# Layer 1 of a four-layer GNN: one column of gathered rows per block is fetched by SP and ScalarE instead of GpSimd

## The edit

In layer 1, GpSimd gathers 51 columns of each block instead of 52. The last column's 128 row numbers are loaded by SP as one line into partition 0 (a new tile of 128 integers for each of the two buffers). SP then takes rows 0 to 63 and ScalarE rows 64 to 127: for each row the engine loads the row number from the tile into a register and issues a plain DMA of 32 floats from the table in DRAM, at that row, to the row's partition. SP does this after the store of the block two before, ScalarE after its write of zeros. VectorE waits for the 51 gathers and for all 128 plain DMAs. SP and ScalarE also wait once for the whole table to be stored.

```diff
+        l1_line = [take(P, dt=I32) for _ in range(2)]
...
+        def fetch_lines(engine, s, parts):
+
+            for p in parts:
+                node = engine.value_load(l1_line[s][0:1, p:p + 1])
+                engine.dma_start(l1_rows[s][p:p + 1, T - 1, :], tab[1][bass.ds(node, 1), :]).then_inc(L1["rows_fetched"][s], 16)
...
-                           L["idx_loaded"][s], L["gathered"][s], turn * (16 * T))
+                           L["idx_loaded"][s], L["gathered"][s], turn * (16 * (T - 1 if L is L1 else T)))
...
+            def fetch_rows(b, s, turn):
+
+                fetch_lines(sp, s, range(0, P // 2))
+
+            def line_load(b, s):
+
+                load_edges(sp, is_unsorted, l1_line[s][0:1, :], "src", lambda ap: by_edge(ap)[:, bass.ds(b * T + T - 1, 1), 0]
+                           .rearrange("p k -> k p"), L1["line_loaded"][s])
...
                 with sp.Fori(1, NPAIR) as i:
                     for s in range(2):
                         loads(2 * i + s, s, i)
+                        if rows:
+                            sp.wait_ge(L1["line_loaded"][s], i * 16 + 16)
                         store_sums(sp, L, n, sums_bufs, 2 * i + s - 2, s)
+                        if rows:
+                            rows(2 * i + s, s, i)
...
-                for t in range(T):
+                for t in range(T - 1 if n == 1 else T):
                     gather(rows[s][:, t, :], tab[n], idx[s][:, t:t + 1], L["gathered"][s])
...
             with act.Fori(1, NPAIR) as i:
                 for s in range(2):
                     bring_near(L1, i, s, l1_w)
+                    act.wait_ge(L1["line_loaded"][s], i * 16 + 16)
                     act.dma_start(fill2_rows[:, bass.ds((2 * i + s) * ZCH, ZCH)], l1_zero).then_inc(L1["target_zeroed"], 16)
+                    fetch_lines(act, s, range(P // 2, P))
...
-                    v.wait_ge(L1["gathered"][s], i * (16 * T) + 16 * T)
+                    v.wait_ge(L1["gathered"][s], i * (16 * (T - 1)) + 16 * (T - 1))
+                    v.wait_ge(L1["rows_fetched"][s], i * (16 * P) + 16 * P)
```

More of the change, by code:

```diff
@@ L306, in build @@
                            "scale_ready")
-        L1 = layer_sems(1, "target_zeroed", "edge_loaded near_ready")
+        L1 = layer_sems(1, "target_zeroed", "edge_loaded near_ready line_loaded rows_fetched")
         L2 = layer_sems(2, "target_scattered row_fetched target_loaded target_used logits_ready dst_loaded diags_ready "
@@ L440, in _, with edge_blocks @@
                 return finish()
-            def edge_blocks(L, idx, edge, name, sums_bufs, n, more=None):
+            def fetch_rows(b, s, turn):
[3 more added lines that the diff above has]
+                           .rearrange("p k -> k p"), L1["line_loaded"][s])
+            def edge_blocks(L, idx, edge, name, sums_bufs, n, more=None, rows=None):
                 def loads(b, s, turn):
@@ L453, in edge_blocks @@
                     loads(s, s, 0)
+                    if rows:
+                        sp.wait_ge(L1["line_loaded"][s], 16)
+                        rows(s, s, 0)
                 with sp.Fori(1, NPAIR) as i:
@@ L462, in _ @@
             store_table(1)
-            edge_blocks(L1, l1_idx, [w.unsqueeze(2) for w in l1_w], "edge_weight", l1_sums, 1)
+            sp.wait_ge(S["table_stored"], TABLES_STORED[1])
+            edge_blocks(L1, l1_idx, [w.unsqueeze(2) for w in l1_w], "edge_weight", l1_sums, 1,
+                        line_load, fetch_rows)
             if stop == 2:
@@ L755, in bring_near @@
                 last.then_inc(L["near_ready"][s], 1)
+            act.wait_ge(S["table_stored"], TABLES_STORED[1])
             for s in range(2):
                 bring_near(L1, 0, s, l1_w)
+                act.wait_ge(L1["line_loaded"][s], 16)
                 act.dma_start(fill2_rows[:, s * ZCH:(s + 1) * ZCH], l1_zero).then_inc(L1["target_zeroed"], 16)
+                fetch_lines(act, s, range(P // 2, P))
             with act.Fori(1, NPAIR) as i:
```

## The computation

```python
    def _L1_gnn_ref(x, a, e):
        src = a[0]
        tgt = a[1]
        msgs = x[src] * e[:, None]
        out = jax.ops.segment_sum(msgs, tgt, num_segments=x.shape[0])
        return out
    ...
    h = jnp.maximum(_layernorm(x, axis=-1), 0.0)
    x = x + _L1_gnn_ref(h, edge_index, edge_weight)
```

## Baseline

| | before |
|---|---|
| time, median | 10280.2 us |
| the profiled execution: its time / its span | 10262.19 / 10260.4 us |
| GpSimd (POOL) busy | 7449.3 us, 73% |
| VectorE (DVE) busy | 5453.1 us, 53% |
| TensorE matmul (PE) busy | 2033.9 us, 20% |
| ScalarE (ACT) busy | 797.2 us, 8% |
| from 3000 to 4000 us (layer 1): GpSimd busy | 379.06 and 379.19 us of each 500 |
| the same, VectorE busy | 67.66 and 77.31 us of each 500 |
| the same, ScalarE busy | 2.46 and 2.81 us of each 500 |
| the same, share of the 16 DMA engines | 0.19 and 0.20 |

### One profiled run, no edit

How to read it: one execution, slowest core, us unless ns; L and a number is a source line. 1 busy time by engine, 2 the same in 40 slices (tenths; PEclk the granted TensorE clock), 3 DMA queues, 4 the chain that set the end, 5 groups by cost and what they waited for, 6 DMA issues and landing times. The chain is left out here.

```text
span 10260.4 us, 49825 instructions
## 1 busy us (share of the span) xinstructions
PE 2033.9 (20%) x9240; PEld 913.5 (9%) x9240; DVE 5453.1 (53%) x10335; ACT 797.2 (8%) x1238; POOL 7449.3 (73%) x7519
## 2 busy tenths in 40 slices
PE   3300000000000000002000000000005777777773
PEld 2200000000000000002000000000004222222221
DVE  9803411112111111112566666668983999999994
ACT  0000000000000000000000000000442111111110
POOL 6877777776777777777777777774766777777774
PEclk9999999999999999996555555555555555555555
DMA  1341211111111111112333333332331111121111
GB/s 29 12 19 30 48 29 29 26 28 39 54 54 54 54 54 50 49 45 60 92 99 96 103 106 106 106 106 73 151 127 26 38 41 35 40 41 37 38 41 25
DMA packets 410121, 586.82 MB, mean 57 GB/s; under 512 B 224134, under 2 KB 344129, under 8 KB 389334
## 3 DMA queue, kind: packets, MB, share of 16 engines
q0 software_dynamic: 232160, 148.47, 10.4%
q1 hardware_dynamic: 118086, 354.04, 10.1%
q10 hardware_dynamic: 59824, 83.85, 3.2%
HBM read 348.70 MB, written 237.17 MB: 57 GB/s over the span
## 5 line engine op out<-in xcount | busy, mean ns | idle before, releaser
L554 POOL DMA_INDIRECT arena<-tab,arena x4992 | 4812.8, 964 | 1517.3 <-issue 1515.2
L554 POOL DMA_INDIRECT arena<-tab_src,arena x1664 | 1615.2, 971 | 502.3 <-issue 502.3
L937 PE MATMUL bank<-w_mlp,arena 64*128 64x256 f32 x3328 | 1019.3, 711 | 0.0
L1225 DVE TENSOR_TENSOR arena<-arena,bank 128x1664 f32<-128x1664 f32 x32 | 60.4, 1888 | 1774.2 <-DMA arena<-tab,arena 1774.2
L1253 DVE TENSOR_TENSOR_SCAN arena<-bank,arena 128x52 f32<-128x52 f32 x2048 | 482.6, 306 | 385.4 <-DMA arena<-fill 374.0
L867 PE MATMUL bank<-arena,from_left 128*128 128x32 f32 x6 | 1.9, 411 | 2829.2 <-DVE arena L986 2232.0
L1156 DVE TENSOR_TENSOR arena<-arena 128x52 f32 x32 | 8.0, 251 | 997.4 <-DMA arena<-tab,arena 994.7
L1453 DVE TENSOR_TENSOR arena<-bank,arena 128x256 f32<-128x256 f32 x1248 | 535.0, 482 | 0.0
L813 ACT ACTIVATE arena<-bank,w_mlp 64x256 f32<-64x256 f32 x832 | 389.7, 468 | 1790.9 <-PE bank L920 1780.4
L1461 DVE TENSOR_REDUCE arena<-arena 128x128 f32<-128x1024 f32 x416 | 502.0, 1207 | 0.0
L554 POOL DMA_INDIRECT fetched<-sums,node_idx_sb x392 | 379.2, 967 | 123.9 <-issue 118.2
(11 more groups left out here) (241 smaller groups left out, 4879.3 us busy)
## 6 DMA issues: line engine op xcount, KB each, us to landing
arena<-tab,arena POOLq DMA_INDIRECT x4992, 2.4
sums<-arena SPq DMA_DIRECT2D x96, 832.0 KB, 3.6
fill<-arena ACTq DMA_DIRECT2D x32, 1664.0 KB, 6.6
arena<-in_edge_attr SPq DMA_DIRECT2D x32, 1664.0 KB, 6.8
arena<-fill SPq DMA_DIRECT2D x32, 1664.0 KB, 7.9
message_logits<-arena SPq DMA_DIRECT2D x32, 1664.0 KB, 11.7
arena<-message_logits SPq DMA_DIRECT2D x32, 1664.0 KB, 7.5
sums<-arena ACTq DMA_DIRECT2D x32, 884.0 KB, 3.6
```

The costliest lines, as they stand in the source:

```text
L554: pool.indirect_dma_start(out=to, out_offset=None, in_=table, in_offset=bass.IndirectOffsetOnAxis(ap=idx, axis=0)).then_inc(done, 16)
L937: last = pe.matmul(to(half), l3_h[q][on, t * P:(t + 1) * P], w_mlp2[on, :], start=False, stop=True)
```

## Forecast, written ahead of the run

The prediction took GpSimd's issue of gathers in layer 1 as the pace, with SP's and ScalarE's added work hidden: 10280 - 40 = 10240 us, range 10232 to 10700.

## Measured

Slower: a run takes 4.0% more time than it did.

The kernel after took 10695.88 us (four runs, 10686.09 to 10700.93) against 10280.01 us for the kernel before: a ratio of 1.0403, 95% interval 1.0385 to 1.0421. It is 416 us, or 4%, slower. The profiled execution of after took 10700.86 us, its span is 10699.0 us.

A forecast was written before the change was run, and what follows sets the result against it.

The forecast's parts named there:

- one in 52 is worth 1.25 us a block and 40 us in all: Layer 1, GpSimd: 52 gathers fill 64.99 us a block; one fewer saves 1.25 us, 40 us over 32 blocks.
- a row costs up to about 0.92 us: SP and ScalarE, layer 1: the most a row may cost while each turn stays under GpSimd's new 63.7 us.
- The allowance of 5 us for the rest of a turn: SP and ScalarE, layer 1: some 5 us a turn for waits for the line and other issues.
- a row costs 0.7 to 0.9 us: SP and ScalarE, layer 1: estimated load, address and issue of one row, making 45 to 58 us a turn.
- a 1.6 us gap: Time between issues at 45.27 and 46.87 us, holding one register load, two branches, a loop's start and cold code.
- SP's 0.23 to 0.25 us: Time taken to issue a DMA to one partition, at a pitch of 0.27 us.
- the rows of a block land in time because blocks are prefetched by two: Layer 1 row fetches: start some 13 us after a block's multiplication begins, with over 100 us to land.
- The strongest way to the other side: Layer 1: rows at 1.1 us or more make SP and ScalarE the pace, about 10,613 us; slower by over 0.2%: 0.38.

## Looking back

### Why the prediction was wrong

**The main cause of the outcome** is the time that ScalarE needs to issue its 64 rows: 75.22 us, with 78.05 us from block to block, where GpSimd's 51 gathers need 63.7 us. With SP's rows fetched by one DMA and ScalarE's side alone left, the kernel took 10675.9 us, nearly the 10695.9 us of the whole change. With one register load per engine and block in place of 64, and all 128 DMAs kept, it took 10232.1 us. So the loads, with the slow issues behind them, and not the DMAs' transport, turn a gain of 40 us into a loss of 416.

**That GpSimd's gathers set the pace before, and that one in 52 is worth 1.25 us a block and 40 us in all: right.** With half of the rows fetched singly the block took 63.80 us instead of 64.98, and the kernel 10235.2 us beside 10272.9 for the kernel before in the same series.

**That SP and ScalarE stay off the path while a row costs up to about 0.92 us: right as a bound.** Rows at 0.40 us cost nothing, rows at 1.0 us did. The allowance of 5 us for the rest of a turn was about 2.5 us on ScalarE (78.05 less 64 x 1.18). On SP, with ScalarE's rows fetched by one DMA, it was 71.99 less 64 x 1.02, or 7 us, which puts SP's bound at 0.89 us.

**That a row costs 0.7 to 0.9 us: wrong, and this is the step that failed.** It was 1.00 us on SP and 1.18 us on ScalarE, in the mean. There were two errors in the term.

- The load and the address were put at half of a 1.6 us gap or less, beside 0.27 us from issue to issue. Half of the gap is 0.8 us, and 0.27 + 0.8 is 1.07 us, beyond the bound of 0.92. The row of 0.7 to 0.9 us that was written down leaves only 0.43 to 0.63 us for load and address. In the medians, all of a row but its issue took 0.974 less 0.264, or 0.71 us, on SP, and 1.140 less 0.479, or 0.66 us, on ScalarE: within half of the gap, but more than the sum let in. The load did not have to be guessed from a gap either. The prediction said that it has no row of its own, but the trace of before has such a load on each engine, of the flag that says whether the edges are sorted. By line it reads:

```profile
L360 ACTq TENSOR_LOAD <-unsorted_i x1: 482/482/482, 31.1 to 31.1; - x1
...
L360 SPq TENSOR_LOAD <-unsorted_i x1: 493/493/493, 45.3 to 45.3; - x1
```

  With 0.49 us for the load and, from the trace of after, 0.08 for address and move, 0.26 for the issue and 0.14 for the small gaps between the four instructions, SP's row is 0.97 us, over the bound. With SP's side alone left, the kernel took 10484.5 us, 2% more than the kernel before.
- ScalarE's issue was priced by SP's 0.23 to 0.25 us. Behind a register load it took 0.479 us. With the loads gone it was 0.247 us, so SP's figure held for ScalarE except in this place, which no row of before showed. In medians, the load added 1.14 - 0.41 = 0.73 us to a row on ScalarE and 0.97 - 0.43 = 0.54 us on SP (0.41 and 0.43 us were their rows with one load a block and each address computed), where its own duration is 0.475 and 0.493 us.

**That the rows of a block land in time because blocks are prefetched by two: right on latency, beside the point on rate.** With one load a block, and with half of the rows fetched singly, each of the 32 multiplications was released by a gather of GpSimd and none by a row. In the kernel after, VectorE started 0.83 us after ScalarE's last issue of a block. Prefetching hides when a row comes, not that an engine issues 64 of them in 75 us and the next block needs 64 more.

**The strongest way to the other side, a row at 1.1 us or more on both engines and about 10,613 us: near the outcome, and only in part for its reason.** ScalarE did become the pace, at 78 us a block where 75 were named, and the time was another 83 us higher. But the reason given, that the load takes the larger part of the 1.6 us gap, did not hold: the load took 0.475 us, and with the address and the small gaps 0.66. ScalarE's row passed 1.1 us because its issue took 0.479 us, and SP's row stayed at 1.00 us. That the figure came so close is partly luck.

Two smaller parts come on top of ScalarE's median row of 1.14 us.

- In after, 131 of ScalarE's 2048 loads took over 0.6 us, 61 us more than the median in all, or 1.9 us a block. 103 of them, among them all 79 that took over 1 us, fall in the time between issue and landing of a wide transfer, ScalarE's own write of zeros (1664 KB, 5.8 us) or SP's store of the sums (832 KB, 3.7 us), though only 220 of the 2048 loads lie there. That these transfers slow the loads is argued from this coincidence; no run left them out.
- Behind the branch that closes ScalarE's loop, once in two blocks, 2.4 to 2.7 us pass before the next instruction, some 1.3 us a block. From one row's load to the next row's 4.5 to 4.8 us pass there, where the other block's turn has 2.2. With ScalarE's 64 rows fetched by one DMA and SP's side left, the pause behind ScalarE's branch was 0.18 to 0.23 us, so it comes with the long loop body. The queue for instructions has this row on the page after, against 46 packets before:

```profile
q14 instruction: 259, 2.12, 0.1%
```

The pause fits code that is fetched again as the longer loop comes round. The Trainium skill, "Runtime: NRT & Kernel Launch", section "Instruction fetch mechanics", says that a taken branch to code outside the engine's small window stalls until that code is fetched; the packets and the pause at the loop's turn agree. The same section puts a register load at about 200 ns a register, in bulk; here, one register at a time from a tile on the chip, it is 475 to 493 ns in the median, and the measurement decides.

### What to carry to other kernels

Before work is moved to an idle engine, price one item of it in that engine's instruction stream (load, address, issue, and the gaps between) and multiply; an engine that is 0% busy in the profile can still have no room for 64 items a block. A gather for 128 partitions costs GpSimd 1.25 us in all, while the same 128 rows cost two other engines 64 x 1.0 us and 64 x 1.18 us, so one of 52 columns was already more than they could take. Half of its rows fetched that way, with the rest by one DMA from a fixed place, cost nothing (10235.2 us). Look for a row of the same instruction anywhere in the trace, even a single one at the kernel's start, before estimating from a gap, and add the small gaps between instructions, here 0.14 us a row.

### What the runs showed of the hardware that was not expected

A plain one-row DMA is issued by ScalarE in 0.247 us, and in 0.479 us when a register load comes ahead of it, with two short register instructions in between; on SP the two figures are 0.24 and 0.264 us. The address being a new one each time is not the reason, as computed addresses left it at 0.247 us. With one load a block, the one row behind the load was issued in 478 to 533 ns in every block and the median row in 0.247 us. Why ScalarE alone pays so much was not found. The first rows behind a wide write of zeros were slow on both engines even without loads: with one load a block, 156 of 2048 one-row issues on each took over 0.6 us, all within 6.3 us of the issue of that write. One-row DMAs with one load a block went out every 0.40 us on both engines at once, 128 in 26 us, beside GpSimd's gathers, and the block still took 63.68 us.
